# Later places for a column block's transposes and router products in a hybrid attention and mixing layer

## The edit

The planned times of a pair's transposes (and with them of ScalarE's copy, which follows by `ED`) and of its router products move later, for column blocks 0 to 6 of each dense stage. `G` is 2.05, the planned length of a group. Block 7 keeps its times.

```diff
--- before.py
+++ after.py
@@ -172,13 +172,13 @@
 
     if cb == 7:
         return START[st + 1] - 0.3 + 0.8 * p
-    return START[st] + G * 16 * (cb + 1) + 1.9 + 4.1 * p
+    return START[st] + G * 16 * (cb + 1) + 8.0 + 6.2 * p
 
 
 def pair_logits_due(st, cb, p):
     if cb == 7:
         return START[st + 1] + 2.1 + 2.05 * p
-    return START[st] + G * 16 * (cb + 1) + 5.9 + 4.0 * p
+    return START[st] + G * 16 * (cb + 1) + 12.1 + 6.2 * p
 
 
 def attn_t_due(idx):
```

## The computation

```python
x = x + attn(layernorm(x))                  # attn @ Wo: dense stages 0 and 1
x = x + ffn(layernorm(x))
x = x + layernorm(x) @ weight.T + bias      # dense stages 2 and 3
x = x + ffn(layernorm(x))
# in ffn:
H_res_logits  = (x_norm @ W_res.T).reshape(B, T, n, n) + H_res_base
H_pre_logits  = x_norm @ W_pre.T + H_pre_base
H_post_logits = x_norm @ W_post.T + H_post_base
```

## Baseline

| what | value |
|---|---|
| time, median of 3 runs | 2314.37 us (2312.54 to 2445.22) |
| time of the profiled execution | 2312.75 us |
| its span, slowest core (core 5) | 2311.2 us |
| TensorE busy | 2152.0 us (93%) |
| VectorE busy | 1553.8 us (67%) |
| ScalarE busy | 1130.3 us (49%) |
| granted TensorE clock, core 5 | 0.982 |
| chain that ended last | PE 75%, DVE 10%, DMA 7%, issue 4%, ACT 3% |
| slab matmuls (L931) | 4096, 925.0 us busy, 31% of the chain |
| pair transposes (L955) | 1% of the chain |

### One profiled run, no edit

The page is one execution under the profiler, slowest core; times in us unless marked ns, Lnnn a source line. Parts: engine busy times, 40 slices in busy tenths (PEclk is TensorE's granted clock), DMA queues, the critical chain, the costliest instruction groups (busy, mean ns, idle before and its releaser), DMA issues.

```text
span 2311.2 us, 49424 instructions; the slowest of 8 cores (2290.7 to 2311.2 us)
## 1 busy us (share of the span) xinstructions
PE 2152.0 (93%) x18272; PEld 1306.1 (57%) x18272; DVE 1553.8 (67%) x3025; ACT 1130.3 (49%) x1568; POOL 194.4 (8%) x335
## 2 busy tenths in 40 slices
PE   3899999999999999999899999999999999999785
PEld 3788655667776777766554444444444444444332
DVE  5899545567777777777310038987588857886287
ACT  4788533455666666666432232465325652342340
POOL 1132211111111111100000000000000000000100
PEclk9999999999999999999999999999999999999887
DMA  9999688889999999999767777698867868688566
GB/s 253 317 318 321 121 122 113 120 124 120 120 117 120 121 125 123 122 107 111 202 201 218 219 233 261 191 301 274 264 211 235 286 212 285 201 258 282 169 253 257
DMA packets 177834, 462.79 MB, mean 200 GB/s; under 512 B 11616, under 2 KB 11904, under 8 KB 165504
## 3 DMA queue, kind: packets, MB, share of 16 engines
q0 software_dynamic: 58336, 163.86, 43.6%
q1 hardware_dynamic: 119264, 295.77, 40.1%
HBM read 489.22 MB, written 144.71 MB: 274 GB/s over the span
## 4 chain that ended last, share of the span: by engine, by line
PE 75%; DVE 10%; DMA 7%; issue 4%; ACT 3%; SPq 0%; DVEq 0%; ACTq 0%; POOLq 0%
PE psm L931 31%; PE psq L829 18%; PE pss L854 7%; PE pv L870 7%; DMA xt<-xq 3%; DVE probs L1472 2%; PE pskv L815 2%; PE psy L1049 2%; PE pskv L812 2%; PE psT L794 2%; PE psD L1033 1%; PE psF L955 1%; DMA wsl<-wo_bf_d 1%; ACT q_bf L1166 1%; DVE Tb L1623 1%
## 5 line engine op out<-in xcount | busy, mean ns | idle before, releaser
L931 PE MATMUL psm<-wsl,actT 128*128 128x512 bf16 x4096 | 925.0, 380 | 6.6 <-DMA wsl<-wbt_bf_d 3.8
L1472 DVE TENSOR_TENSOR probs<-pss,mask 128x1024 f32<-128x1024 f32 (+6 forms) x585 | 534.0, 938 | 189.7 <-PE pss L854 167.4
L931 PEld LDWEIGHTS psm<-wsl,actT 128*128 128x128 bf16 x4096 | 389.6, 98 | 454.6 <-issue 23.4
L1188 ACT ACTIVATE probsT<-probs 128x1024 bf16<-128x1024 f32 (+1 forms) x436 | 454.4, 1046 | 367.0 <-DVE probs L1472 359.4
L829 PE MATMUL psq<-lnT_own,wq_bf 128*128 128x512 bf16 x2048 | 507.3, 380 | 7.2 <-DMA wq_bf<-wq 4.6
L870 PEld LDWEIGHTS pv<-vt,probsT 128*128 128x128 bf16 x3446 | 228.1, 98 | 106.5 <-issue 21.9
L1485 DVE TENSOR_TENSOR xs<-psm,xs 128x512 f32<-128x512 f32 x128 | 87.4, 686 | 295.7 <-PE psm L931 194.0
L870 PE MATMUL pv<-vt,probsT 128*128 128x129 bf16 x3446 | 268.9, 220 | 15.9 <-ACT probsT L1188 7.1
L854 PE MATMUL pss<-q_bf,kfm 128*128 128x128 bf16 x3446 | 264.5, 219 | 16.6 <-ACT q_bf L1166 7.8
L1204 ACT ACTIVATE xb<-xs,nm 128x512 bf16<-128x512 f32 x128 | 92.1, 720 | 375.5 <-DVE xs L1485 374.5
L829 PEld LDWEIGHTS psq<-lnT_own,wq_bf 128*128 128x128 bf16 x2048 | 184.6, 98 | 160.4 <-issue 10.9
(11 more groups left out here) (169 smaller groups left out, 1710.2 us busy)
## 6 DMA issues: line engine op xcount, KB each, us to landing
wsl<-wo_bf_d SPq DMA_DIRECT2D x64, 1024.0 KB, 7.8
wsl<-wbt_bf_d SPq DMA_DIRECT2D x64, 1024.0 KB, 8.3
xt<-xk SPq DMA_DIRECT2D x48, 1024.0 KB, 9.9
wq_bf<-wq POOLq DMA_DIRECT2D x128, 256.0 KB, 10.1
wo_bf_d<-wo POOLq DMA_DIRECT2D x32, 1024.0 KB, 11.7
wbt_bf_d<-wbt POOLq DMA_DIRECT2D x32, 1024.0 KB, 20.7
x_d<-xs SPq DMA_DIRECT2D x128, 256.0 KB, 9.0
xbuf<-x_d POOLq DMA_DIRECT2D x12, 2048.0 KB, 12.7
```

The costliest lines, as they stand in the source:

```text
L931: ins = pe.matmul(psm[t][:], actT[st % 2][:, f, 128 * t:128 * (t + 1)], wsl[k % 4][:, ff, :], start=(f == 0), stop=(f == NF - 1 and st < 2))
L1188: act.activation(probsT[:, n % 3, 0:w], probs[:, n % 2, 0:w], AF.Exp, scale=SLOPES[h]).then_inc(s_ex, 1)
L1472: ins = v.tensor_tensor(probs[:, n % 2, 128 * pos:128 * (pos + cnt)], pss[n % 2][:, 128 * pos:128 * (pos + cnt)], mask[:, 128 * b:128 * (b ...
```

## Forecast, written ahead of the run

The prediction took TensorE as the bound where the change acts, and about half of 5.7 us of its waits, say 3 us, to go: 2314.4 - 3 = 2311 us, range 2303 to 2321 us.

## On the chip

The kernel needs nearly the same time, 0.47% more.

| kernel | median us | before, on the same chip | ratio of its runs to before, 95% |
|---|---|---|---|
| changed | 2324.97 (lowest 2323.75) | 2314.1 | 1.0047 [1.0032, 1.0063] |
| changed, measured again on another chip | 2315.47 (2312.7 to 2319.61) | 2311.41 | 1.0014 [0.9988, 1.004] |

The change is slower by about half a per cent in the first measurement, 2325 us against 2314 us. The second interval, 0.9988 to 1.004, includes no difference; the two overlap between 1.0032 and 1.004.

What follows compares the result with a forecast made beforehand.

Steps and rivals of the forecast that it cites:

- TensorE is the bound in the dense stages, and the moved work is filler that costs the same anywhere: From 1150 to 2150 us slab matmuls keep TensorE busy 874.1 us; transposes sit between them as filler, no instruction added.
- I expect about half of the 5.7 us to go: TensorE's waits before transposes (1.5 us) and router products (4.2 us), 1150 to 2150 us: about 3 us saved.
- One wait of 3.7 us: Single wait within the router products' 4.2 us; may belong to a stage's last block, whose times the change leaves alone.
- may shrink or grow by a microsecond or two: TensorE's waits before stream transposes sharing psF (4.7 us) and norm transposes (2.5 us), with pair copies in other places.
- The way to the other side: Later ScalarE pair copies keep psF full when TensorE wants it: 1.0 us in each of 28 blocks, about 2342 us.

## Review

### Why the prediction was wrong

The prediction was 2311 us, 3 us less than before, with a range of 2303 to 2321 us. Measured were 2324.97 us, 0.47% more than before by the ratio (10.9 us between the medians, 2314.1 and 2324.97), and about 4 us more than before in a second measurement on another chip (2315.47 against 2311.41 us).

**The main cause.** Each engine works in the order fixed at build time. A pair's transposes, and ScalarE's copy of them, are done while the next column block runs, and the later places put five of ScalarE's 64 copies behind ScalarE work that waits for VectorE: in block 3 of stages 1 to 3 behind the four first terms of the streams, which wait for the last coefficient, and in block 7 of stages 1 and 2 behind the norm's steps. The copy is then late by the rest of that wait and, for the larger part, by the work that the wait pushed in front of it: in block 3 of stage 1 by 4.9 us, 0.35 us of it wait and 4.5 us the four terms; in block 3 of stages 2 and 3 the terms had just begun when the transposes came, and the copy was late by their length alone (core 2 of the changed kernel, stage 2: terms from 1743.74 us, transposes done at 1745.1, copy at 1748.28). TensorE, which is the bound, ran out of matmuls placed before the router products and waited 2.6 us there, 0.9 us in block 3 of stages 2 and 3, and 0.6 to 0.7 us in the two blocks 7. On the mean of eight cores these five blocks grew by 2.2, 1.0, 1.0, 0.6 and 0.7 us, 5.5 us together of the 8.7 us that the dense stages grew, and 5.7 of 7.4 us in the second profile. With only the ten pairs of these places moved the kernel took 1.0026 times the time before, and the mean span of its eight cores rose by 5.1 us (95% interval 2.8 to 7.4), within the intervals as much as with all 56 pairs moved (4.5 us, 2.7 to 6.2; another chip). With all the others moved and these ten left alone the mean span rose by 0.3 us (-2.5 to 3.1), and the dense stages took 0.7 us less than before.

**TensorE is the bound in the dense stages, and the moved work is filler that costs the same anywhere: right.** In the stage without stream work blocks 2 to 6 took 28.9 us each before and after, and with only the 26 pairs moved beside which ScalarE has no stream work the dense stages changed by -0.1 us.

**"I expect about half of the 5.7 us to go", the 5.7 us being what transposes and router products waited before: this step failed.** Instead of 3 us off, waits of this kind were added: they waited 7.0 us after (1.4 and 5.6) on the slowest core, and 7.1 us instead of 5.2 on the mean of the eight cores. One wait of 3.7 us was thought to lie perhaps at a stage's end, but it stood in block 5 of stage 3, in front of router products whose copy on ScalarE was behind first terms that had waited for a load. Kernel before, core 5:

```profile
2067.05 1.24 ACT L1231 ACTIVATE xbuf<-xbuf,bi,cf 128x1024 f32<-128x1024 f32 x1 [3.45 <-DMA xbuf<-x_d]
...
2069.24 0.61 PE L955 MATMUL psF<-ident,xb 128*128 128x128 bf16 x8
...
2075.82 0.99 ACT L1218 COPY xbT<-psF 128x1024 bf16<-128x1024 bf16 x1
...
2076.95 0.37 PE L972 MATMUL psL<-wrpp_bf,xbT 128*128 128x24 bf16 x8 [3.65 <-ACT xbT L1218]
```

The transposes were done at about 2069.9 us and their copy started at 2075.82 us, after ScalarE had caught up with what the load had held. So the trace before already showed the mechanism, with a load in VectorE's place, that the change then multiplied; I took it for an isolated case and did not ask what held the copy. That wait went away. But the streams of stage 3 are a chain of loads and stores of their own, and what TensorE gained in block 5 (4.4 us on the mean of the cores) it mostly gave back waiting for them in block 6 (3.6 us). How much of the remaining 0.7 us is a gain is open, since with nothing moved in this part of stage 3 the two blocks came out 0.7 us shorter as well. Timeline of the changed kernel, core 2:

```profile
2113.39 4.64 ACT L1231 ACTIVATE xbuf<-xbuf,bi,cf 128x1024 f32<-128x1024 f32 x4 [15.62 <-DMA xbuf<-x_d]
...
2116.25 1.89 PE L931 MATMUL psm<-wsl,actT 128*128 128x512 bf16 x8 [0.48 <-DVE xs L1485]
...
2123.57 1.23 ACT L1241 ACTIVATE xp_bf<-xp,mb,r 128x1024 bf16<-128x1024 f32 x1
2125.05 1.01 PE L981 MATMUL psF<-ident,xp_bf 128*128 128x128 bf16 x8 [6.91 <-ACT xp_bf L1241]
```

ScalarE had waited 15.62 us for the load, TensorE then 6.91 us for ScalarE. That wait differs from core to core (2.7 to 6.9 us).

**That the waits of stream and norm transposes "may shrink or grow by a microsecond or two": too small a term.** The sum took it as nothing. The stream transposes waited 10.7 us instead of 4.7 on the slowest core, 6.7 instead of 3.7 on the mean of the cores. Of the 10.7 us, 6.9 are the wait just shown. Another 1.3 us stands in block 4 of stage 3, where a pair's transposes now come directly before the stream's in the one buffer `psF`, and TensorE waits for the copy between them; every kernel with that pair moved has block 4 longer by 1.5 us, and no other has. On the changed kernel, core 2:

```profile
2055.46 1.01 ACT L1218 COPY xbT<-psF 128x1024 bf16<-128x1024 bf16 x1 [0.74 <-PE psF L955]
...
2056.62 0.61 PE L981 MATMUL psF<-ident,xp_bf 128*128 128x128 bf16 x8 [1.30 <-ACT xbT L1218]
```

The norm transposes waited the same 2.5 us.

**The way to the other side was "the later pair copies fall beside the norm and stream copies" with one microsecond in each of 28 blocks, 2342 us: right engine, wrong place and size.** It is ScalarE's copy that comes late, but only in five blocks (in a sixth, block 4 of stage 3, it holds `psF` in front of the stream's transposes). The neighbours alone do not do it: the four terms take 4.6 us before and after the change. It takes a neighbour that waits for another engine, so that it starts late and its length falls on the moment when the copy is due.

**The clock was a term that the sum did not have.** In block 3 of stage 1, after the longest of these waits, TensorE's clock fell on six of the eight cores, and eight matmuls took 3.18 us instead of 1.89 (core 2). This is 1.3 us there, on the mean of the eight cores about 1 us of the 2.2 us.

**What stays open.** By the mean span of the eight cores on the second chip the change costs 4.5 us, and the ten pairs account for that within the intervals. Why the first measurement shows some 10 us on its chip is not known. Of the 9.9 us between its two profiles, 2.4 us lie in blocks 0 and 1, where the ten pairs have no part, and 1.4 us ahead of the dense stages, where nothing was changed; with only quiet pairs moved, those of blocks 0 and 1 among them, blocks 0 and 1 grew by 0.5 us. Both parts look like chance in the loads, which no run isolates.

### What to carry to other kernels

When work is moved to a later place in a fixed order, look at what it passes on every engine, not only on the busy one. A copy of 1 us that slips behind an instruction waiting for a third engine inherits the rest of that wait and the length of the instruction itself, and hands what is not covered to the engine that is the bound (here 0.35 and 4.5 us of lateness, and 2.6 us of waiting); the place is found by listing, for each moved piece, the neighbours on the copying engine and what each waits for. A wait that the trace before shows once is a model of what a move can make elsewhere: ask what held its releaser before counting it as gain.

### What the runs showed of the hardware

A single idle time of 2.57 us on TensorE in the middle of a busy stage was followed by a granted clock of 0.56 over the next 3.1 us, and eight matmuls took 3.18 us instead of 1.89. The same wait did not have the same price on every core: in the same profile, after 2.62 and 2.59 us idle at the same place on two other cores, the clock stayed up and eight matmuls took 1.89 us. With five of ScalarE's copies put ahead of the work that had held them, an idle time of 1.70 us at nearly the same place left the clock up on seven cores, and one of 2.05 us on the eighth was followed by seven matmuls in 3.19 us. So the cost of a wait is more than its length on some cores and not on others, and a mean over the cores mixes the two.
